# Four gathers of a block at the head of every second step of GpSimd, where two stood at the head of each step

## The chip, the cores and the metric

One core of a Trainium2 chip runs the whole kernel. The metric is the device time of one execution in microseconds (us). Three runs of the kernel before took 1965.26, 1965.68 and 1966.86 us, with a median of 1965.68 us. All tensors are float32.

## The reference, cut to what matters

1024 samples each look up 32 embedding rows of 64 numbers. Two layers of a compressed interaction network follow, and then a small MLP.

```python
e = jnp.stack([tbl_0[ids[:, 0]], ..., tbl_31[ids[:, 31]]], axis=1)   # 1024 x 32 x 64
# layer 0 and layer 1 of the interaction network, h = e at first, x0 = e always
z = jnp.einsum('bhd,bmd->bhmd', h, x0).reshape(batch, H * M, dim)
out = relu(jnp.einsum('bcd,oc->bod', z, W) + b)     # 128 outputs per layer
# layer 0: outputs 0..63 are the next h, outputs 64..127 are kept; layer 1: all 128 are kept
z = sum over dim of the kept outputs                 # 1024 x 192
y = mlp(concatenate([z, dense_ctx]))                 # 208 -> 512 -> 256 -> 1
```

## The kernel before, in words

**Blocks and steps.** The batch is worked through in 64 blocks of 16 samples. A block is two steps of 8 samples, each 8 x 64 = 512 columns wide, so there are 128 steps, called m here. The steps are written out in a body of four (c = 0, 1, 2, 3) and this body is a loop on every engine: 32 iterations, the first and the last of them (on GpSimd and SyncE the last two) written out apart. An even step (c = 0 or 2) is the first half of a block.

**What a step does.** VectorE (DVE) makes products of the replicated 64 hidden rows with rotated copies of the embeddings: `prod[1]` (L703), half of `z4` (L710), `prod[2]` (L715), `prod[3]` (L721), the other half of `z4` (L724), and, for the next step, `prod[0]` (L649), the product of layer 0. ScalarE (ACT) rounds each product of layer 1 to a short float: `zh[u]` (L466), u = 0, 1, 2 from `prod[1..3]`, u = 3, 4 from `z4`. What the rounding left out, `zl[u]`, is the product less `zh[u]`: GpSimd (POOL) computes it for u = 0, 1, 2 (L299), VectorE for u = 3 and 4 (L670). TensorE (PE) multiplies `zh[u]` with two parts of the weights (L828, L829) and `zl[u]` with one (L835), all into one bank, `out1`. In a step of c = 1 the part u = 2 has two tiles and not three.

**Order on TensorE.** Step m on TensorE is: the second half of step m-1, that is `zh` and `zl` of u = 1 and 4 and then of u = 2, with `zl[2]` last; layer 0 of step m+1 (L810, L812, which lets ScalarE replicate the hidden rows of m+1, L479); then `zh` of u = 3 and 0, `zl[3]`, the tiles that aren't split (L818), `zl[0]`. TensorE can wait only where an operand is missing: for `zl[u]` that is the wait in `lows`, one line ahead of L835.

**Order on ScalarE.** A step is: copy x of step m+2 (L448), round u = 0, round u = 3, in even steps copy the left rows (L454), `finish_l1` of m-1 (L472, waits for the last `zl[2]` matmul of m-1), round u = 1, `replicate_h0(m+1)` (L479, two instructions, waits for L812), round u = 2, round u = 4, `replicate_h1(m+1)` (L479, four instructions), in even steps `round_left` (L460), `finish_l0(m+1)` (L496).

**Order on GpSimd.** A step is `gathers(i, c)` and then `low_part` for u = 0, 1, 2 (L299). A block needs four gathers, indirect DMAs of 128 rows of 256 bytes each (L265) that GpSimd itself issues from the indices in `idx[b]`. Before them, once per block and in the even step, GpSimd waits until SyncE has written out what `emb[b]` held and until the indices are there, and counts `gather_started` up. The even step issues gathers 0 and 1, the odd step gathers 2 and 3, with no wait of its own. The block gathered is three blocks ahead. The last gathers are those of steps 120 and 121.

**SyncE** issues the other DMAs in program order. In odd steps, at the end, it waits until all four gathers of the block landed and writes `emb[b]` to a scratch tensor in HBM (L244), from which the rotated copies (L361), `xrep` (L371) and the left rows (L255) are read; ahead of that in the same step it loads the indices of a later block into `idx[b]` (L349) after a wait for the writes of the block that `idx[b]` served.

**What ties the engines.** Every product, `zh[u]`, `zl[u]` and PSUM bank here has one buffer, so a step can begin on one engine only where the last one was used up on the next: `prod[1]`, `prod[2]` and `prod[3]` of step m+1 wait for `zl[0]`, `zl[1]` and `zl[2]` of step m; `zh[u]` and `zl[u]` of m+1 wait for TensorE's `zl[u]` matmuls of m (`split_used`).

Of the kernel before, what the change touches and what calls it, by code (L numbers as in the profile page):

```python
# [31 lines left out]
LAST = STEPS - 1  # L32
# [7 lines left out]
GATHERS = FIELDS * ROWS // P  # L40
GROUP = P // ROWS
AHEAD = 3
WRITTEN = 16 * 2 * GATHERS
# [30 lines left out]
def in_parts(u, c):  # L74
    return SIZES[u] - (u == 2 and c == 1)
# [3 lines left out]
def cin_mlp(nc, ids_first, ids, first_row, tables, dense_t, w0_first, w0_second, w0l_first, w0l_second, w1, b0, b1,  # L79
            w_top1, b_top1, w_top2, b_top2, w_top3, y):  # L80
    ctx = ExitStack()
    with ctx:
# [6 lines left out]
        def sem(name):  # L89
            return ctx.enter_context(nc.semaphore(name))  # L90
# [63 lines left out]
        idx_loaded = [sem(f"idx_loaded{b}") for b in range(2)]  # L154
        gather_started = sem("gather_started")
# [3 lines left out]
        scratch_written = [sem(f"scratch_written{b}") for b in range(2)]  # L159
# [61 lines left out]
        def known(i):  # L221
            return isinstance(i, int)
# [4 lines left out]
        def is_up_to(i, c, m):  # L227
            return not known(i) or BODY * i + c <= m

        def written(b, nth):  # L230
            return nth * WRITTEN - (WRITTEN_APART if b == 0 else 0)
# [27 lines left out]
        @block.gpsimd  # L259
        def _(pool):  # L260

            def gather(b, rows, g):
                pool.indirect_dma_start(  # L265
                    out=emb[b][:, g, :], out_offset=None, in_=tables,
                    in_offset=bass.IndirectOffsetOnAxis(ap=rows[:, g:g + 1], axis=0),
                ).then_inc(gathered[b], 16)

            def known_rows(n):  # L270
                return ids_sb[:, n * GATHERS:(n + 1) * GATHERS]

            def gathers(i, c):
                n, b = i * 2 + c // 2 + AHEAD, (c // 2 + AHEAD) % 2
                if known(i) and n == AHEAD:
                    if c % 2 == 0:
                        pool.wait_ge(scratch_written[b], AHEAD // 2 * WRITTEN)
                    rows = known_rows(n)
                else:
                    if c % 2 == 0:  # L280
                        pool.wait_ge(scratch_written[b], written(b, i + (c // 2 + AHEAD) // 2))
                        pool.wait_ge(idx_loaded[b], (i + c // 2) * 16)
                        pool.sem_inc(gather_started, 1)
                    rows = idx[b]
                for g in range(c % 2 * 2, c % 2 * 2 + 2):
                    gather(b, rows, g)

            def gather_first(half, g, gathered):
                k = half * HGATHERS + g
                pool.indirect_dma_start(  # L290
                    out=emb[0][:, k, :], out_offset=None, in_=tables,
                    in_offset=bass.IndirectOffsetOnAxis(ap=idx[0][:, k:k + 1], axis=0),
                ).then_inc(gathered, 16)

            def low_part(m, u, size, product):
                pool.wait_ge(zh_made[u], m + 1)
                if not known(m) or m > 0:
                    pool.wait_ge(split_used[u], m)
                pool.tensor_tensor(zl[u][:, 0:size, :], product[:, 0:size, :], zh[u][:, 0:size, :].bitcast(F32),  # L299
                                   ALU.subtract).then_inc(zl_made[u], 1)  # L300

            def step(i, c):
                m = i * BODY + c
                if is_up_to(i, c, LAST - 2 * AHEAD):
                    gathers(i, c)
                low_part(m, 0, in_parts(0, c), prod[1])
                low_part(m, 1, in_parts(1, c), prod[2])
                low_part(m, 2, in_parts(2, c), prod[3])

            pool.wait_ge(ids_first_loaded, 16)  # L310
            pool.tensor_tensor(idx[0][:, :].rearrange("p (h g) -> p h g", g=HGATHERS),
                               ids_first_sb[:, 0:GATHERS].rearrange("p (h g) -> p h g", g=HGATHERS),
                               ids_first_sb[:, GATHERS:].unsqueeze(1).broadcast_to([P, HALVES, HGATHERS]),
                               ALU.add).then_inc(idx_made, 1)
            pool.wait_ge(idx_made, 1)
            for g in range(HGATHERS):
                gather_first(0, g, first_gathered[g])
            for g in range(HGATHERS):
                gather_first(1, g, gathered[0])
            pool.wait_ge(ids_loaded, 32)  # L320
            pool.tensor_tensor(ids_sb[:, :].rearrange("p (n g) -> p n g", g=GATHERS),
                               ids_sb[:, :].rearrange("p (n g) -> p n g", g=GATHERS),
                               first_row_sb[:, :].unsqueeze(1).broadcast_to([P, BLOCKS, GATHERS]),
                               ALU.add).then_inc(rows_made, 1)
            pool.wait_ge(rows_made, 1)
            for n in range(1, AHEAD):
                if n >= 2:
                    pool.wait_ge(first_written, WRITTEN_APART)
                    pool.wait_ge(scratch_written[0], written(0, 1))
                for g in range(GATHERS):  # L330
                    gather(n % 2, known_rows(n), g)
            for c in range(BODY):
                step(0, c)
            with pool.Fori(1, ITERS - 2) as i:
                for c in range(BODY):
                    step(i, c)
            for k in (ITERS - 2, ITERS - 1):
                for c in range(BODY):
                    step(k, c)
# [631 lines left out]
```

## Time and profile before

| what | value |
|---|---|
| median of three runs | 1965.68 us |
| the profiled execution's own time | 1966.06 us |
| its span, first to last instruction | 1964.2 us |
| TensorE busy | 1928.5 us, 98% of the span |
| VectorE busy | 1913.2 us, 97% |
| GpSimd busy | 1826.3 us, 93% |
| ScalarE busy | 1729.8 us, 88% |
| granted TensorE clock, mean | 0.999 |
| DMA traffic, mean | 185 GB/s |

Four engines are busy nearly all of the time, so the busy shares alone don't say which of them sets the pace. For that the rows below give single instructions in order of time: the start of an instruction less the end of what it needed is how long that result lay ready.

### The profile page before, as it was taken

What the parts mean: (1) busy time and instruction counts of PE and PEld (TensorE: products, weight loads), DVE (VectorE), ACT (ScalarE), POOL (GpSimd) and SP (SyncE); (2) the same over time, 40 slices, a digit from 0 to 9 for tenths busy, and PEclk for the clock granted to TensorE, in tenths of its full rate; (3) what the DMA queues carried; (4) which work ended last, traced back from release to release, by engine and by line L of the source; (5) the groups of instructions that cost most, each with busy time, mean ns of one, the idle gap of its engine ahead of it and who ended that gap; (6) DMA issues with size and microseconds to landing.
All of it is one profiled execution on the core that took longest, in us unless ns stands there. A gap on an engine that the chain in (4) does not pass through costs nothing.

```text
span 1964.2 us, 28729 instructions
## 1 busy us (share of the span) xinstructions
PE 1928.5 (98%) x7240; PEld 1361.1 (69%) x7240; DVE 1913.2 (97%) x1246; ACT 1729.8 (88%) x1959; POOL 1826.3 (93%) x646
## 2 busy tenths in 40 slices
PE   3999999999999999999999999999999999999999
PEld 1767777776776776776777777677677677677776
DVE  5999999999999999999999999999999999999995
ACT  4889899998998998998899899899899899889986
POOL 4999999999999999999999999999999999999883
PEclk9999999999999999999999999999999999999999
DMA  7987777777787777787787787787787777777730
GB/s 203 244 216 184 197 193 184 197 193 184 193 195 179 197 193 181 194 193 187 190 196 187 184 199 192 181 196 195 180 194 194 184 192 198 183 187 196 187 93 1
DMA packets 277281, 364.27 MB, mean 185 GB/s; under 512 B 116353, under 2 KB 116737, under 8 KB 277138
## 3 DMA queue, kind: packets, MB, share of 16 engines
q1 hardware_dynamic: 265298, 351.62, 72.6%
q0 software_dynamic: 8192, 8.40, 1.9%
q10 hardware_dynamic: 3776, 4.07, 0.8%
q8 instruction: 6, 0.10, 0.0%
q14 instruction: 9, 0.07, 0.0%
HBM read 347.02 MB, written 16.78 MB: 185 GB/s over the span
## 4 chain that ended last, share of the span: by engine, by line
PE 96%; issue 2%; DVE 1%; ACT 1%; DMA 0%; ACTq 0%; DVEq 0%
PE out L810 22%; PE out L835 21%; PE out L829 21%; PE out L828 21%; PE out L818 7%; PE out L812 1%; PE hrep L876 0%; ACT hrep L479 0%; DVE prod L721 0%; PE xr L876 0%; PE lz L876 0%; DVE zl L770 0%; DVE zl L670 0%; PE z L903 0%; DMA w0lb_sb<-in_w0l_second 0%
## 5 line engine op out<-in xcount | busy, mean ns | idle before, releaser
L299 POOL TENSOR_TENSOR zl<-prod,zh 128x2048 fp32r<-128x2048 f32 (+2 forms) x384 | 1581.7, 4150 | 30.6 <-ACT zh L466 20.7
L828 PE MATMUL out<-zh,w1h 128*128 128x512 f32 x1888 | 736.5, 390 | 0.8 <-ACT relu L472 0.8
L829 PE MATMUL out<-zh,w1l 128*128 128x512 f32 x1888 | 736.6, 390 | 0.0
L466 ACT ACTIVATE zh<-prod 128x2048 fp32r<-128x2048 f32 (+2 forms) x384 | 665.0, 1732 | 23.4 <-DVE prod L715 10.8
L479 ACT ACTIVATE hrep<-out,b_sb 32x512 f32<-32x512 f32 (+1 forms) x768 | 496.1, 646 | 127.5 <-PE out L812 117.5
L835 PE MATMUL out<-zl,w1h 128*128 128x512 f32 x1888 | 566.0, 418 | 0.2 <-POOL zl L299 0.2
L810 PE MATMUL out<-prod,w_sb 128*128 128x512 f32 x1024 | 463.7, 596 | 32.0 <-issue 27.1
L835 PEld LDWEIGHTS out<-zl,w1h 128*128 128x128 f32 x1888 | 354.3, 188 | 128.3 <-issue 61.5
L828 PEld LDWEIGHTS out<-zh,w1h 128*128 128x128 f32 x1888 | 354.7, 188 | 103.3 <-issue 29.9
L829 PEld LDWEIGHTS out<-zh,w1l 128*128 128x128 f32 x1888 | 354.4, 188 | 76.4
L810 PEld LDWEIGHTS out<-prod,w_sb 128*128 128x128 f32 x1024 | 194.9, 191 | 228.6 <-issue 218.7
L670 DVE TENSOR_TENSOR zl<-z,zh 128x1024 fp32r<-128x1024 f32 x256 | 312.2, 1220 | 8.3 <-ACT zh L466 5.0
L721 DVE TENSOR_TENSOR prod<-hrep,rot_high 128x2048 f32<-128x2048 f32 x128 | 292.3, 2284 | 0.0
L715 DVE TENSOR_TENSOR prod<-hrep,rot_high 128x2048 f32<-128x2048 f32 x128 | 292.3, 2284 | 0.0
L703 DVE TENSOR_TENSOR prod<-hrep,rot_low 128x2048 f32<-128x2048 f32 x128 | 292.3, 2284 | 0.0
L649 DVE TENSOR_TENSOR prod<-xr,rot_low 128x2048 f32<-128x2048 f32 x127 | 290.2, 2285 | 0.6 <-ACT xr L448 0.4
L265 POOL DMA_INDIRECT emb<-in_tables,idx x240 | 228.4, 952 | 55.2 <-issue 53.0
L466 ACT ACTIVATE zh<-z 128x1024 fp32r<-128x1024 f32 x256 | 259.9, 1015 | 3.5
L818 PE MATMUL out<-prod,w_sb 128*128 128x512 f32 x320 | 158.0, 591 | 0.1
L724 DVE TENSOR_TENSOR z<-hrep,rot_low 128x1024 f32<-128x1024 f32 x128 | 156.9, 1226 | 0.0
L710 DVE TENSOR_TENSOR z<-hrep,rot_low 128x1024 f32<-128x1024 f32 x128 | 156.9, 1226 | 0.0
L674 DVE TENSOR_REDUCE sums<-relu 128x1536 f32 (+2 forms) x66 | 112.5, 1705 | 0.0
(69 smaller groups left out, 720.9 us busy)
## 6 DMA issues: line engine op xcount, KB each, us to landing
rot_low<-fields_dram SPq DMA_DIRECT2D x512, 256.0 KB
rot_high<-fields_dram SPq DMA_DIRECT2D x512, 256.0 KB
xrep<-fields_dram SPq DMA_DIRECT2D x252, 128.0 KB
left_y<-fields_dram SPq DMA_DIRECT2D x256, 64.0 KB
left_x<-fields_dram SPq DMA_DIRECT2D x252, 64.0 KB
fields_dram<-emb SPq DMA_DIRECT2D x502, 32.0 KB
emb<-in_tables,idx POOLq DMA_INDIRECT x244
w_sb<-in_w ACTq DMA_DIRECT2D x1, 1024.0 KB
```

The source lines that it names most:

```text
L299: pool.tensor_tensor(zl[u][:, 0:size, :], product[:, 0:size, :], zh[u][:, 0:size, :].bitcast(F32), ALU.subtract).then_inc(zl_made[u], 1)
L466: act.activation(zh[u][:, 0:size, :], product[:, 0:size, :], ACT.Copy).then_inc(zh_made[u], 1)
L479: op = act.activation(hrep[j][to, :], out0[h, :], ACT.Relu, bias=b0_sb[h, :])
L670: nc.vector.tensor_tensor(zl[3 + k][:, :, :], z4[:, :, :], zh[3 + k][:, :, :].bitcast(F32), ALU.subtract).then_inc(zl_made[3 + k], 1)
L703: nc.vector.tensor_tensor(prod[1][:, :, :], repeated(hrep[0], LOW), low[:, :, :], ALU.mult).then_inc(p1_made, 1)
L715: nc.vector.tensor_tensor(prod[2][:, :, :], repeated(hrep[0], LOW), high[:, :, :], ALU.mult).then_inc(p2_made, 1)
L721: nc.vector.tensor_tensor(prod[3][:, :, :], repeated(hrep[1], LOW), high[:, :, :], ALU.mult).then_inc(p3_made, 1)
L810: nc.tensor.matmul(out0[:, :], w0_sb[:, t, :], prod[0][:, t, :], start=t == 0, stop=False)
L818: mm = nc.tensor.matmul(out1[:, :], w1_sb[:, tiles(P3, t, t + 1).start, :], prod[3][:, t, :], start=False, stop=False)
L828: nc.tensor.matmul(out1[:, :], w1h[:, k, :], zh[u][:, t, :], start=start and t == 0, stop=False)
L829: nc.tensor.matmul(out1[:, :], w1l[:, k, :], zh[u][:, t, :], start=False, stop=False)
L835: mm = nc.tensor.matmul(out1[:, :], w1h[:, FIRST[u] + t, :], zl[u][:, t, :], start=False, stop=stop and t == size - 1)
```

## The change

The four gathers of a block stand together at the head of the even step. The odd step issues none. The waits that stood ahead of gathers 0 and 1 now stand ahead of all four, at the same place in the program. The number of gathers, their indices, their order among themselves, and everything on the other engines are unchanged.

```diff
             def gathers(i, c):
                 n, b = i * 2 + c // 2 + AHEAD, (c // 2 + AHEAD) % 2
                 if known(i) and n == AHEAD:
-                    if c % 2 == 0:
-                        pool.wait_ge(scratch_written[b], AHEAD // 2 * WRITTEN)
+                    pool.wait_ge(scratch_written[b], AHEAD // 2 * WRITTEN)
                     rows = known_rows(n)
                 else:
-                    if c % 2 == 0:
-                        pool.wait_ge(scratch_written[b], written(b, i + (c // 2 + AHEAD) // 2))
-                        pool.wait_ge(idx_loaded[b], (i + c // 2) * 16)
-                        pool.sem_inc(gather_started, 1)
+                    pool.wait_ge(scratch_written[b], written(b, i + (c // 2 + AHEAD) // 2))
+                    pool.wait_ge(idx_loaded[b], (i + c // 2) * 16)
+                    pool.sem_inc(gather_started, 1)
                     rows = idx[b]
-                for g in range(c % 2 * 2, c % 2 * 2 + 2):
+                for g in range(GATHERS):
                     gather(b, rows, g)
...
             def step(i, c):
                 m = i * BODY + c
-                if is_up_to(i, c, LAST - 2 * AHEAD):
+                if c % 2 == 0 and is_up_to(i, c, LAST - 2 * AHEAD):
                     gathers(i, c)
```

## Rows read from the trace of the kernel before

**Rows 1.** The page's first part: busy time, share of the span, instructions.
```profile
PE 1928.5 (98%) x7240; PEld 1361.1 (69%) x7240; DVE 1913.2 (97%) x1246; ACT 1729.8 (88%) x1959; POOL 1826.3 (93%) x646
```

**Rows 2.** TensorE's waits, 130 to 1930 us: for whom, total us, times, longest.
```profile
PE out L828 <- ACT relu L472: 0.8, 1, 0.8
```

**Rows 3.** GpSimd's timeline, 993 to 1064 us (start, length, operation, idle before); steps 64-69.
```profile
993.34 8.10 POOL L299 TENSOR_TENSOR zl<-prod,zh 128x2048 fp32r<-128x2048 f32 x2
1001.59 0.96 POOL L265 DMA_INDIRECT emb<-in_tables,idx  x1 [0.16 <-issue]
1002.85 0.94 POOL L265 DMA_INDIRECT emb<-in_tables,idx  x1 [0.30 <-issue]
1003.81 11.49 POOL L299 TENSOR_TENSOR zl<-prod,zh 128x2048 fp32r<-128x2048 f32 x3
...
1017.68 12.64 POOL L299 TENSOR_TENSOR zl<-prod,zh 128x2048 fp32r<-128x2048 f32 x3
...
1033.10 12.63 POOL L299 TENSOR_TENSOR zl<-prod,zh 128x2048 fp32r<-128x2048 f32 x3 [0.42 <-issue]
...
1048.10 12.60 POOL L299 TENSOR_TENSOR zl<-prod,zh 128x2048 fp32r<-128x2048 f32 x3
```

**Rows 4.** TensorE's timeline: the `zl[2]` matmuls of steps 64, 65, 66, 67, 68.
```profile
1003.36 0.84 PE L835 MATMUL out<-zl,w1h 128*128 128x512 f32 x3
...
1018.54 0.62 PE L835 MATMUL out<-zl,w1h 128*128 128x512 f32 x2
...
1033.10 0.84 PE L835 MATMUL out<-zl,w1h 128*128 128x512 f32 x3
...
1047.88 0.84 PE L835 MATMUL out<-zl,w1h 128*128 128x512 f32 x3
...
1062.65 0.84 PE L835 MATMUL out<-zl,w1h 128*128 128x512 f32 x3
```

**Rows 5.** GpSimd's timeline in the first 53 us: gathers in a row.
```profile
20.93 0.94 POOL L265 DMA_INDIRECT emb<-in_tables,ids_sb  x1 [6.41 <-DMA fields_dram<-emb]
...
24.68 0.94 POOL L265 DMA_INDIRECT emb<-in_tables,ids_sb  x1 [0.30 <-issue]
34.67 0.94 POOL L265 DMA_INDIRECT emb<-in_tables,ids_sb  x1 [9.05 <-DMA fields_dram<-emb]
...
39.67 12.63 POOL L299 TENSOR_TENSOR zl<-prod,zh 128x2048 fp32r<-128x2048 f32 x3 [2.81 <-ACT zh L466]
```

**Rows 6.** GpSimd's timeline from 67 us: steps 2 and 4.
```profile
70.61 12.65 POOL L299 TENSOR_TENSOR zl<-prod,zh 128x2048 fp32r<-128x2048 f32 x3 [0.95 <-ACT zh L466]
...
101.02 12.65 POOL L299 TENSOR_TENSOR zl<-prod,zh 128x2048 fp32r<-128x2048 f32 x3
```

**Rows 7.** TensorE's timeline: the `zl[2]` matmuls of steps 2 and 4.
```profile
83.43 0.86 PE L835 MATMUL out<-zl,w1h 128*128 128x512 f32 x3
...
113.72 0.74 PE L835 MATMUL out<-zl,w1h 128*128 128x512 f32 x2
```

**Rows 8.** ScalarE's timeline from 1022 to 1033 us, from `replicate_h0(67)` to rounding u = 0.
```profile
1022.86 1.31 ACT L479 ACTIVATE hrep<-out,b_sb 64x512 f32<-64x512 f32 x2 [1.17 <-PE out L812]
...
1026.51 2.62 ACT L479 ACTIVATE hrep<-out,b_sb 32x512 f32<-32x512 f32 x4
...
1030.47 0.60 ACT L448 ACTIVATE xr<-xrep 128x512 f32<-128x512 f32 x1
1031.10 1.92 ACT L466 ACTIVATE zh<-prod 128x2048 fp32r<-128x2048 f32 x1
```

**Rows 9.** VectorE's timeline: `prod[1]` of steps 7, 11, 67 and 71.
```profile
140.64 2.29 DVE L703 TENSOR_TENSOR prod<-hrep,rot_low 128x2048 f32<-128x2048 f32 x1
...
199.61 2.29 DVE L703 TENSOR_TENSOR prod<-hrep,rot_low 128x2048 f32<-128x2048 f32 x1
...
1028.41 2.28 DVE L703 TENSOR_TENSOR prod<-hrep,rot_low 128x2048 f32<-128x2048 f32 x1
...
1087.71 2.29 DVE L703 TENSOR_TENSOR prod<-hrep,rot_low 128x2048 f32<-128x2048 f32 x1
```

**Rows 10.** All gathers from `idx` (L265), then L290's first: duration ns min/median/max; timeline.
```profile
L265 POOL DMA_INDIRECT emb<-in_tables,idx x240: 940/952/963, 67.5 to 1833.1; - x120
4.07 1.09 POOL L290 DMA_INDIRECT emb<-in_tables,idx  x1 [0.28 <-POOL idx L311]
```

**Rows 11.** Stretches: us, busy time of PE, PEld, DVE, ACT, POOL, granted clock, DMA share, GB/s.
```profile
60.00:100.00 40.00, 39.88 (x152) 28.06 (x152) 38.81 (x26) 34.90 (x41) 37.37 (x14) 1.00 0.99 243
```

**Rows 12.** TensorE's timeline: layer 0 of step 68.
```profile
1033.78 3.59 PE L810 MATMUL out<-prod,w_sb 128*128 128x512 f32 x8
```

## The prediction

> **What bounds the kernel now.** The busy shares come first: TensorE 98%, VectorE 97%, GpSimd 93%, ScalarE 88% [rows 1]. That says only that no engine has much room, so the list of waits comes next. Between 130 and 1930 us TensorE waited for another engine once, for 0.8 us [rows 2]. TensorE sets the pace. Its `zl[2]` matmuls of step 64 start at 1003.36 and those of step 68 at 1062.65 [rows 4], so an iteration of four steps takes 59.29 us. Could VectorE go faster? Early on, before TensorE has fallen behind, its `prod[1]` of steps 7 and 11 lie 58.97 us apart; later, of steps 67 and 71, 59.30 [rows 9]. So VectorE has 0.33 us of room in an iteration. GpSimd's room is the 0.42 us of idle ahead of its first subtraction of step 67 [rows 3]; ahead of the others there is about none.
>
> The question for this change is not how much GpSimd does, which stays nearly the same, but how long each `zl` has lain ready when TensorE takes it. The tightest is `zl[2]`, the last of a step's three. Its end is the end of the merged row of three subtractions [rows 3], its use the row of TensorE [rows 4]:
>
> step 65 (c=1): 1003.81 + 11.49 = 1015.30, used 1018.54, ready 3.24 us early.
> step 66 (c=2): 1017.68 + 12.64 = 1030.32, used 1033.10, 2.78 us.
> step 67 (c=3): 1033.10 + 12.63 = 1045.73, used 1047.88, 2.15 us.
> step 68 (c=0): 1048.10 + 12.60 = 1060.70, used 1062.65, 1.95 us.
>
> **The change part by part.** *Added to even steps.* Two gathers more. A gather starts 1.26 us after the one before it (1001.59 and 1002.85) [rows 3], so two more cost 2 x 1.26 = 2.52 us ahead of the three subtractions. No four in a row stand in the loop of before, but at the start they do: the first and the fourth start at 20.93 and 24.68, 1.25 us apiece [rows 5]. All 240 gathers of the loop took 940 to 963 ns; the slowest anywhere is the very first, 1.09 us [rows 10]. So the two cost between 2.50 and 2.80 us (each 0.14 longer); I take 2.52, the row of the loop.
>
> *Removed from odd steps.* From the end of `zl[2]` of step 64 (993.34 + 8.10 = 1001.44) to the first subtraction of step 65 (1003.81) is 2.37 us [rows 3]. Without gathers the next subtraction follows at once. GpSimd's own time per iteration thus grows by about 2 x (2.52 - 2.37) = 0.3 us at most, inside its 0.42 of room. It doesn't become the bound. The odd step also has no use for the gain: it only takes back what the even step lost, since GpSimd can't start before `zh[0]` is there. So `zl` of odd steps comes about when it did.
>
> *The waits.* They stay at the same instruction of the even step. GpSimd stood still for them only in the start, 6.41 and 9.05 us [rows 5], ahead of gathers that don't move. SyncE takes the gathered rows at the end of the odd step, so landings that come earlier bring nothing. I cost both at 0. The start of step 0 is covered too: two more gathers fit into the 2.81 us in which GpSimd waited for `zh` [rows 5]; without that cover they would cost 2.52 once.
>
> *What is late.* In c=2 steps 2.52 is less than 2.78: no stall, with 0.26 us over. In c=0 steps `zl[2]` is ready 1.95 us early and comes 2.52 us later. Where TensorE did wait for it, its matmul started 0.05 us after the subtraction's end (step 4: 101.02 + 12.65 = 113.67, start 113.72) [rows 6, 7]. The stall is 2.52 - 1.95 + 0.05 = 0.62 us, in every fourth step.
>
> *Does it come back each iteration?* A stall that pushes only TensorE would happen once: TensorE would then be late by 0.62 and find `zl[2]` ready ever after. It repeats if TensorE's lateness is handed to GpSimd again. I follow it. After step 64's `zl[2]`, TensorE runs without a gap to layer 0 of step 67. ScalarE waits for exactly that: `replicate_h0(67)` starts at 1022.86 after 1.17 us of idle for L812 [rows 8]. From there ScalarE is without a gap to the rounding of `zh[0]` of step 67 (1031.10 to 1033.02; the copy ahead of it starts at 1030.47) [rows 8], though VectorE's product had ended at 1028.41 + 2.28 = 1030.69 [rows 9]. GpSimd's first subtraction of step 67 starts at 1033.10, 0.08 after `zh[0]`, coming out of its idle of 0.42 [rows 3]. Then come three subtractions, the gathers, three subtractions and TensorE's `zl[2]` of step 68. In this ring nothing has slack but the 1.95 us at its end. Its length after the change:
>
> 1022.86 - 1003.36 = 19.50 (TensorE), 1033.10 - 1022.86 = 10.24 (ScalarE), 1060.70 - 1033.10 = 27.60 (GpSimd), + 2.52 + 0.05 = 59.91 us.
>
> That is longer than TensorE's own 59.29 by 0.62 us: the stall comes back in each iteration.
>
> *The sum.* Early TensorE is hardly behind: `zl[2]` of step 4 is used with the wait just seen, so the first time costs the full 2.52 us (step 2 brings 1.5 of it: 0.95 of its 2.52 vanishes in GpSimd's wait there, and 0.17 in its lead, 83.26 against 83.43) [rows 6, 7]. From step 8 to step 120, the last c=0 step with gathers, there are 29 steps of 0.62 = 18.0 us. Together 20.5 us. The profiled execution took 1966.06 us (span 1964.2 and 1.9 around it), which becomes 1986.6; against the median of 1965.7, which lies 0.4 below it, 1986.2. I forecast 1986.
>
> **The rivals.**
>
> *Half of it.* If the rounding of `zh[0]` in step 67 is really held by VectorE and not by ScalarE's own row of work, the lateness goes to GpSimd only through VectorE, which it reaches in the next iteration. The stall then comes every second time: 2.5 + 29 x 0.31 = 11.5 us, 1977. For it: VectorE's product ended only 0.41 us before the rounding started, and ScalarE's copy-to-rounding pitch could hide a wait. Against: the ScalarE rows join without a gap [rows 8].
>
> *Once only.* The buffers take it up: the 1.95 us is too short by 0.6, for the ends of subtractions on GpSimd are rough in a profile. If `zl[2]` is really free 2.6 us early, only the start's 2.5 us stay: 1968, within what can't be told from no change. Against: the 0.05 us of step 4 shows the recorded end and the real one close together.
>
> *A gather costs more in a burst.* Each 0.1 us more in a burst adds 29 x 0.1 = 2.9 us; at 0.3 us more for each of the two added it is 0.6 x 29 = 17 us more, 2003. Against: the four in a row at the start [rows 5].
>
> *Faster.* TensorE's 59.29 us contains something that GpSimd's gathers beside it cost, in odd steps, where TensorE's second half of the step before runs during the gathers. If odd steps free of gathers give TensorE back its lead until VectorE's 58.97 binds, 0.33 us in each of some 23 iterations is 7.6 us, less the start's 2.5: 1961. It would decide only if `zl[2]` of c=0 steps, too, could be 2.57 us late for nothing. TensorE without stalls [rows 2] while GpSimd did gather speaks against both.
>
> *The clock falls.* A pause in TensorE might drop it from 2.4 to 1.2 GHz for what follows. The trace: in the stretch from 60 to 100 us TensorE paused for 0.12 us in all and the granted clock stayed 1.00 [rows 11]; no pause of 0.6 us is shown in the loop with its clock. If after each of 30 stalls only the L810 group, 3.59 us [rows 12], ran at half speed, that is 108 us on top of the forecast, 2094. The Trainium skill (TensorE: Matmul & The Clock Gate, HAM oscillation) says that a kernel whose TensorE idles between groups of matmuls can fall back to the half clock at every group, so that the penalty is paid each time; by that rule the change would come out far above my forecast. As far as the row goes, the trace does not show this here.
>
> **How the numbers follow.** Stall each iteration, 0.62 us: 0.62. Half: 0.19. Once only: 0.10. Faster: 0.05. Gather bursts dearer: 0.03. Clock: 0.01. The likeliest one's own range is 0.45 to 0.80 us per iteration, 2.5 + 13.1 and 2.5 + 23.2 us, 1981 to 1992: the lower end if 0.17 us of slack hides in the ring, the upper if both added gathers are near the 1.09 us row. The range takes in the half case with the same uncertainty, from 1973, and leaves out the once-only, the faster, the dear bursts and the clock, 0.19 together. About 0.2% (3.9 us) is what a measurement of this kernel can tell from no change. Slower by more: 0.62 + 0.19 + 0.03 + 0.01 = 0.85; within: 0.10; faster: 0.05.
>
> **What would show it.** TensorE's waits get a new line, L835 (or its weight load) on GpSimd's `zl`, some 30 times in all, at c=0 steps alone, about 0.6 us each and 2.5 or less in the first. `prod[1]` of steps 67 and 71 lie 59.9 us apart. GpSimd's four gathers take 4.9 us from end of subtraction to the next. In odd steps no gather and no idle, but at c=3 a wait for `zh` stays. ScalarE's wait for L812 at the odd steps stays near 1.2 us. I am wrong if the wait is there but the period stays 59.3 (once only), if it comes every second iteration, if c=2 steps stall as well, or if TensorE's wait is for ScalarE's `zh` and not for `zl`.

## The result, and the profile after

| | before | changed |
|---|---|---|
| median | 1966.25 us (4 runs) | 1991.94 us (4 runs) |
| profiled execution, its span | 1966.06, 1964.2 us | 1991.57, 1989.7 us |
| ratio | | 1.0131 (95%: 1.0119 to 1.0143) |

The change makes the kernel 25.7 us slower, 1.3%. The forecast was slower by 20.3 us, to 1986, with a range to 1992: the direction and the place were right, the loss came out 5.4 us larger than forecast, and the result lies at the very edge of the range.

The profile page's first part and the first line of its fourth (the chain that ended last), kernel after:

```profile
PE 1940.0 (97%) x7240; PEld 1357.4 (68%) x7240; DVE 1922.0 (97%) x1246; ACT 1724.6 (87%) x1959; POOL 1825.2 (92%) x646
...
PE 74%; POOL 13%; issue 9%; DMA 2%; SPq 1%; DVE 1%; ACT 0%; POOLq 0%; ACTq 0%; DVEq 0%
```

GpSimd is busy for as long as before (1825.2 against 1826.3 us) [rows 1], so no work was added. But in the kernel before the chain ran along TensorE for 96% of the span, and GpSimd had no share that the line shows:

```profile
PE 96%; issue 2%; DVE 1%; ACT 1%; DMA 0%; ACTq 0%; DVEq 0%
```

Now it runs along GpSimd for 13% of the span. The list of waits says where. TensorE's waits after, 130 to 1930 us (for whom, total us, times, longest; the first line is its matmuls, the second its weight loads, which for each matmul are an instruction of their own):

```profile
PE out L833 <- POOL zl L297: 13.0, 29, 0.5
PEld out L833 <- POOL zl L297: 28.6, 48, 0.9
```

Before, the same stretch had one wait, for ScalarE [rows 2]. Now there are 29 of matmuls for GpSimd's `zl` (L833 after is L835 before). The two lines overlap in time and are not to be added. Of the 48 waits of weight loads, 29 stand at the same places. The other 19 stand ahead of `zl[1]` of the same c=0 steps and last 0.2 us or less; no matmul is listed as waiting there, and TensorE waits for GpSimd's `zl[2]` later in the same step anyway. Steps 66 to 68 on GpSimd, kernel after (start, length, operation):

```profile
1033.92 12.65 POOL L297 TENSOR_TENSOR zl<-prod,zh 128x2048 fp32r<-128x2048 f32 x3
1047.50 12.65 POOL L297 TENSOR_TENSOR zl<-prod,zh 128x2048 fp32r<-128x2048 f32 x3 [0.93 <-ACT zh L464]
1060.30 0.96 POOL L265 DMA_INDIRECT emb<-in_tables,idx  x1 [0.16 <-issue]
...
1064.06 0.94 POOL L265 DMA_INDIRECT emb<-in_tables,idx  x1 [0.30 <-issue]
1065.02 24.10 POOL L297 TENSOR_TENSOR zl<-prod,zh 128x2048 fp32r<-128x2048 f32 x6
```

At c=0 the head takes 1065.02 - 1060.15 = 4.87 us, where it took 2.37 [rows 3]. The row of six holds the subtractions of steps 68 and 69 without a gap: the odd step gives back what the even one lost and nothing more. Ahead of step 67 GpSimd now idles for 0.93 us for `zh`, which had been 0.42.

TensorE's timeline after, the `zl[2]` matmuls of steps 4, 64, 67 and 68:

```profile
116.30 0.96 PE L833 MATMUL out<-zl,w1h 128*128 128x512 f32 x3 [0.46 <-POOL zl L297]
...
1017.63 0.96 PE L833 MATMUL out<-zl,w1h 128*128 128x512 f32 x3 [0.47 <-POOL zl L297]
...
1062.27 0.84 PE L833 MATMUL out<-zl,w1h 128*128 128x512 f32 x3
...
1077.73 0.96 PE L833 MATMUL out<-zl,w1h 128*128 128x512 f32 x3 [0.42 <-POOL zl L297]
```

Steps 64 and 68 (c=0) lie 60.10 us apart, against 59.29 before [rows 4]; each waits, and step 67 (c=3) does not. Another thing is in these rows: the three matmuls take 0.96 us where TensorE had waited and 0.84 where it hadn't.

VectorE's `prod[1]` of steps 67 and 71, after, are 60.10 us apart as well, against 59.30 [rows 9]:

```profile
1042.65 2.28 DVE L701 TENSOR_TENSOR prod<-hrep,rot_low 128x2048 f32<-128x2048 f32 x1
...
1102.75 2.28 DVE L701 TENSOR_TENSOR prod<-hrep,rot_low 128x2048 f32<-128x2048 f32 x1
```

**Where the time went.** Over steps 40 to 111 an iteration takes 60.09 us on the average, 0.79 more than the 59.30 before. From step 4 to step 120 that is 29 x 0.79 = 22.9 us. Step 4's `zl[2]` matmuls start at 116.30 instead of 113.72 [rows 7], 2.58 us later. Together 25.5, and the spans differ by 25.5.

### The profile page after: what moved, and what is told of

It reads as the page before. It is cut to its first block, busy times and chain, and to the rows that moved or that the text cites. A ratio compares the mean times of both kernels' runs of the same rounds, so it can differ in the third digit from the quotient of the medians.

```text
span 1989.7 us, 28729 instructions
## 1 busy us (share of the span) xinstructions
PE 1940.0 (97%) x7240; PEld 1357.4 (68%) x7240; DVE 1922.0 (97%) x1246; ACT 1724.6 (87%) x1959; POOL 1825.2 (92%) x646
## 4 chain that ended last, share of the span: by engine, by line
PE 74%; POOL 13%; issue 9%; DMA 2%; SPq 1%; DVE 1%; ACT 0%; POOLq 0%; ACTq 0%; DVEq 0%
PE out L808 19%; PE out L833 17%; PE out L826 15%; PE out L827 15%; POOL zl L297 11%; PE out L816 6%; POOL emb L265 2%; PE out L810 1%; DMA idx<-ids_sb 1%; SPq L359 0%; PE hrep L874 0%; DMA emb<-in_tables,ids_sb 0%; DMA emb<-in_tables,idx 0%; DMA fields_dram<-emb 0%; SPq L255 0%
## 5 line engine op out<-in xcount | busy, mean ns | idle before, releaser
L833 PE MATMUL out<-zl,w1h 128*128 128x512 f32 x1888 | 570.8, 421 | 14.0 <-POOL zl L297 14.0
L833 PEld LDWEIGHTS out<-zl,w1h 128*128 128x128 f32 x1888 | 350.0, 188 | 155.7 <-issue 61.5
L265 POOL DMA_INDIRECT emb<-in_tables,idx x240 | 227.5, 948 | 63.8 <-issue 61.0
L470 ACT ACTIVATE relu<-out,b_sb 128x512 f32<-128x512 f32 x128 | 88.0, 688 | 51.5 <-PE out L833 32.7
```

Source lines behind the costliest of these rows:

```text
L833: mm = nc.tensor.matmul(out1[:, :], w1h[:, FIRST[u] + t, :], zl[u][:, t, :], start=False, stop=stop and t == size - 1)
```

## The experiments

Eleven kernels were run. Each time stands beside runs of the kernel before of the same series (1966.42, 1966.57 and 1966.33 us). The length of an iteration and its legs are averages over 18 iterations, worked out from starts and ends in each trace.

**Theory.** The stall is at `zl[2]` of c=0 steps and comes back in each iteration through a ring: TensorE from there to layer 0 of step c=3, ScalarE to `zh[0]` of c=3, GpSimd's three subtractions, its gathers, its three subtractions of c=0, and TensorE again. **Rivals.** Each block gathered together costs its share, wherever it stands; TensorE is stalled once only; it is VectorE, not ScalarE, that hands the lateness on.

### Which of the two even steps

The edits are shown against the kernel before, cut to the lines that matter. The waits and `gather_started` stand ahead of gather 0, wherever it is.

```diff
+AT_HEAD = ((0, 1, 2, 3), (), (0, 1), (2, 3))    # c0_only: gathers at the head of c = 0, 1, 2, 3
+AT_HEAD = ((0, 1), (2, 3), (0, 1, 2, 3), ())    # c2_only
...
-                for g in range(c % 2 * 2, c % 2 * 2 + 2):
+                for g in AT_HEAD[c]:
                     gather(b, rows, g)
```

> Four gathers stand together only at c=0 steps; the blocks of c=2 keep two and two. Theory (the stall is at zl[2] of c=0 steps alone, in a ring through TensorE, ScalarE and GpSimd): the whole loss stays, an iteration of 60.1 us, 1990 to 1992 us, since the gathers at c=2 stand outside the ring. Rival (each block that is gathered together costs its share): half the loss, 1979.

Measured: 1991.25 us, ratio 1.0127 (1.0110 to 1.0144), an iteration of 60.10 us. Half of the moves give 24.8 us, nearly the whole loss.

> Four gathers stand together only at c=2 steps. Theory: zl[2] of c=2 steps lay ready 2.78 us early in the kernel before, and 2.5 fits into it: an iteration stays at 59.3 us, and only the start costs up to 1.5 us in step 2: 1966 to 1968. Rival (each block costs its share): 1979.

Measured: 1968.24 us, ratio 1.0011 (1.0002 to 1.0021), an iteration of 59.32 us. The other half costs 1.8 us, a little over the 1968 that was expected at most. Most of it is in the start: from 130 us on, TensorE's matmuls had no more than one wait for GpSimd. Their list of waits there (c2_only):

```profile
PE out L830 <- ACT relu L474: 0.8, 1, 0.8
PE out L837 <- POOL zl L301: 0.4, 1, 0.4
```

The rest is the 0.02 us an iteration, 0.6 us in all. At c=2 `zl[2]` is ready 0.26 us before its first matmul starts, as the prediction had it, but this was nothing to spare: the weight load of that matmul starts 0.22 us ahead of it, behind the same wait for `zl[2]`, so it came at the last moment, and in some iterations a few hundredths of a us late.

So the price hangs on the step, not on the number of gathers that stand together. The rival of a share for each block falls.

### How many

```diff
+AT_HEAD = ((0, 1, 2), (3,), (0, 1, 2), (3,))    # three_one
+AT_HEAD = ((), (0, 1, 2, 3), (), (0, 1, 2, 3))  # odd: the waits move with gather 0
```

> Three gathers at the head of even steps, one at the head of odd steps. Theory (a threshold of 1.95 us at c=0): one more gather is 1.26 us late and fits, so TensorE never waits after the start, which costs 1.3 us once: 1967 to 1968. Rival (the loss grows with the gathers moved): half the loss, 1979.

Measured: 1967.03 us, ratio 1.0003 (0.9994 to 1.0013), an iteration of 59.30 us; at c=0 `zl[2]` is still ready 0.65 us early. One gather more at c=0 is free and two cost 25 us.

> All four gathers of a block, with their waits, at the head of odd steps, none in even steps. Theory: zl[2] lay ready 3.24 us early at c=1 and 2.15 at c=3, and at c=3 part of the 2.5 us goes into GpSimd's idle time of 0.42 there, and the steps before are 2.4 us early; so no stall in the loop, an iteration of 59.3 us and some 1.5 us at the start: 1966 to 1968. Rival (four gathers together cost TensorE or the queues something wherever they stand): as the changed kernel, 1990 or so.

Measured: 1968.25 us, ratio 1.0010 (1.0001 to 1.0020), an iteration of 59.30 us; `zl[2]` is ready 1.5 us early at c=1 and 0.5 at c=3. All four gathers can stand together, at the other head. The start costs more than three_one's: TensorE's `zl[2]` of step 3 waits.

### The slope inside the ring and outside it

Against the changed kernel, cut:

```diff
+        spare = sb("spare", [P, 112], I32)          # behind relu
...
             def step(i, c):
+                if c == 0 and is_up_to(i, c, LAST - 2 * AHEAD):   # delay_c2: c == 2
+                    for part in (slice(0, 56), slice(56, 112)):
+                        pool.tensor_tensor(spare[:, part], ids_sb[:, part], ids_sb[:, part], ALU.add)
                 low_part(m, 0, in_parts(0, c), prod[1])
```

> The changed kernel, with two small additions of 128x56 integers to a spare tile on GpSimd ahead of the subtractions of c=0 steps, d us of work in each (d read from the trace, some 0.5). Theory (GpSimd between the gathers and zl[2] of c=0 lies in the ring): an iteration grows by all of d, and the time by 30 d, some 15 us over the changed kernel: 2007. Rival (TensorE is stalled once and the loss comes from elsewhere): as the changed kernel, 1992.

Measured: 2008.61 us, ratio 1.0211 (1.0194 to 1.0228), an iteration of 60.67 us.

> The changed kernel, with the same two additions ahead of the subtractions of c=2 steps. Theory: c=2 is outside the ring, zl[2] lies ready 0.9 us early there in the changed kernel, and GpSimd idles 0.9 us ahead of c=3: no cost, 1992, up to 0.5 us more for the start. Rival (GpSimd's total work binds): as with the additions at c=0, 2007.

Measured: 1993.90 us, ratio 1.0140 (1.0123 to 1.0157), an iteration of 60.17 us. GpSimd's timeline in delay_c2, steps 66 and 67:

```profile
1034.26 0.52 POOL L307 TENSOR_TENSOR spare<-ids_sb 128x56 int32<-128x56 int32 x2
1034.73 12.67 POOL L298 TENSOR_TENSOR zl<-prod,zh 128x2048 fp32r<-128x2048 f32 x3
1047.91 12.66 POOL L298 TENSOR_TENSOR zl<-prod,zh 128x2048 fp32r<-128x2048 f32 x3 [0.51 <-ACT zh L468]
```

GpSimd's idle ahead of step 67 shrinks from 0.93 to 0.51 us: the additions at c=2 are paid out of idle time. At c=0 the same additions make the head 5.35 instead of 4.86 us, 0.49 more. The two kernels differ in nothing but the step of the additions, and by 0.50 us an iteration, 14.7 us in all: at c=0 each microsecond counts once per iteration. delay_c2 was still 2.0 us over the changed kernel, more than the 0.5 expected, and delay_c0's iteration 0.58 longer for additions of 0.49. Both had the spare tile, which led to the last experiment below.

### Who hands the lateness on

Against the changed kernel; before_swap is the same edit to the kernel before:

```diff
             def step(i, c):                      # ScalarE; swap_c3
-                if not first and is_up_to(i, c, LAST - 2):
+                if c not in (3,) and not first and is_up_to(i, c, LAST - 2):
                     copy_x(m + 2, b)
                 round_split(m, 0, in_parts(0, c), p1_made, prod[1])
+                if c in (3,) and not first and is_up_to(i, c, LAST - 2):
+                    copy_x(m + 2, b)
```

> The changed kernel, but on ScalarE at c=3 steps the rounding of zh[0] stands ahead of the copy of x instead of behind it. Theory (TensorE's lateness reaches GpSimd through ScalarE's own row of work): the ring is shorter by the copy's 0.63 us until VectorE's product holds the rounding, some 0.5 us later than before at most: an iteration of 59.6 to 59.7 us and 12 to 15 us less in all, 1977 to 1981. Rival (it is VectorE's product that holds the rounding): no gain, 1992.

Measured: 1975.88 us, ratio 1.0049 (1.0033 to 1.0066), an iteration of 59.56 us: 16.1 us of the 25.7 come back. ScalarE's timeline in swap_c3, from `replicate_h0(67)`:

```profile
1028.08 1.31 ACT L477 ACTIVATE hrep<-out,b_sb 64x512 f32<-64x512 f32 x2 [1.17 <-PE out L812]
...
1034.99 0.68 ACT L494 ACTIVATE relu<-out,b_sb 64x512 f32<-64x512 f32 x1
1035.80 1.92 ACT L464 ACTIVATE zh<-prod 128x2048 fp32r<-128x2048 f32 x1
```

and VectorE's product that it rounds:

```profile
1033.48 2.28 DVE L703 TENSOR_TENSOR prod<-hrep,rot_low 128x2048 f32<-128x2048 f32 x1
```

The leg from `replicate_h0` to GpSimd's first subtraction is 9.71 us instead of 10.24. The rounding now starts 0.04 us after VectorE's product (1035.76), so beyond these 0.54 us VectorE holds it. In the changed kernel it was ScalarE's own row of work.

> The kernel before with ScalarE's rounding of zh[0] ahead of the copy of x at c=3 steps. Theory (the ring is the bound only in the changed kernel; in the kernel before TensorE alone is): an iteration stays at 59.30 us and the time at 1966, within 1 us. Rival (the exchange in ScalarE's order is a gain of its own, in any kernel): as much faster as it made the changed kernel, 1951.

Measured: 1965.91 us, ratio 0.9999 (0.9989 to 1.0008), an iteration of 59.30 us. The exchange is worth 16 us in the one kernel and nothing in the other: with two gathers at c=0 the ring has slack, and TensorE alone is the bound.

### Does a stall cost more than the lateness?

Against the kernel before, cut:

```diff
+AT_HEAD = ((0, 1, 2), (3,), (0, 1, 2), (3,))
...
+                if c == 0 and is_up_to(i, c, LAST - 2 * AHEAD):
+                    for k in range(3):           # three_four: range(4), 28 columns each
+                        part = slice(k * 37, (k + 1) * 37)
+                        pool.tensor_tensor(spare[:, part], ids_sb[:, part], ids_sb[:, part], ALU.add)
```

Here `spare` stands behind all other tiles, so that it moves none.

> Three gathers at the head of even steps and one at odd steps, with three small additions of 128x37 integers ahead of the subtractions of c=0 steps (some 0.74 us in all, to be read from the trace), so that the head of c=0 takes about 4.35 us against 4.86 in the changed kernel and 2.37 before. What is asked: does a stall of TensorE cost more than the lateness itself? Theory (once stalled, TensorE's row of work after the wait is 0.14 us longer, so a stall that has begun keeps itself going): an iteration takes 60.09 - (4.86 - 4.35) = 59.58 us. Rival (the stall costs the lateness alone, and 0.18 us of the changed kernel's iteration is something else of its four gathers): 59.40 to 59.45 us.

> As the one before, with four additions of 128x28 integers (some 0.92 us), the head of c=0 at about 4.53 us. Theory (a stall costs 0.14 us over the lateness): an iteration of 60.09 - (4.86 - 4.53) = 59.76 us. Rival (the lateness alone): 59.60 to 59.63 us.

Measured: 1976.58 and 1980.94 us, ratios 1.0052 (1.0035 to 1.0069) and 1.0074 (1.0057 to 1.0091), iterations of 59.60 and 59.75 us. These hit the first theory's numbers and prove nothing by it. The heads came out shorter than assumed, 4.25 and 4.40 us, and with them that theory gives 59.48 and 59.63. The missing 0.12 is GpSimd itself. In the changed kernel it waited for `zh` in 500 to 1500 us; in three_three its list of waits over that stretch has no such line:

```profile
POOL emb L267 <- issue: 31.1, 135, 0.3
```

The additions had used up its idle time, and it became the bound in both; the period can't tell the two apart. What does tell is a single leg, from the start of `zl[2]` of c=0 to the start of `replicate_h0` at c=3, in which TensorE works without a gap: 19.50 us in before, c2_only, three_one, odd and before_swap, where it did not wait for `zl[2]`; 19.64 in the changed kernel, c0_only, swap_c3, three_three and three_four, where it did. In the first part of it, from `zl[2]` to layer 0, it is 0.68 against 0.80. (The kernels with the tile behind `relu` stand apart, with longer legs: 19.57 in before_shifted below, without the wait, 19.68 in delay_c0 and delay_c2, with it.) The extra is the same after the short waits of swap_c3 as after the long ones. In swap_c3 (and three_three) the list names no wait of a matmul at all, since the matmul ahead is still running when `zl[2]` comes; the weight loads show it (swap_c3):

```profile
PEld out L835 <- POOL zl L297: 11.1, 29, 0.4
```

So the extra belongs to having waited. Most of it can be seen in the rows. The weight loads of the `zl[2]` matmuls, step 64 in the kernel before and step 68 in the changed one:

```profile
1003.13 0.64 PEld L835 LDWEIGHTS out<-zl,w1h 128*128 128x128 f32 x3
...
1077.73 0.53 PEld L833 LDWEIGHTS out<-zl,w1h 128*128 128x128 f32 x3 [0.84 <-POOL zl L297]
```

Without a wait the first load starts 0.23 us ahead of its matmul here (1003.36 [rows 4]; 0.22 on the average), under the matmul before. After a wait both are recorded at 1077.73, and the first matmul takes 0.50 us in place of 0.39: the load no longer runs ahead of it. That is 0.11 of the 0.14 us. No run changed this alone, so it is read from rows and not shown by an experiment.

### Where the tiles lie

```diff
         relu = sb("relu", [P, 1 + HALVES, SC])
+        spare = sb("spare", [P, 112], I32)        # nothing reads or writes it
```

> The kernel before with a tile of 128x112 integers that nothing uses, put between relu and the weights, which moves all later tiles by 448 bytes a partition. In both kernels with additions, TensorE's two middle steps of an iteration were 0.09 us longer than in the changed kernel. Theory (where the tiles lie changes TensorE's pace): an iteration of 59.38 to 59.45 us and 1969 to 1970. Rival (it came from the additions on GpSimd): 59.30 and 1966.

Measured: 1973.13 us, ratio 1.0035 (1.0022 to 1.0047), an iteration of 59.52 us: slower by 6.8 us, more than expected, for a tile that nothing uses. TensorE's groups over 500 to 1500 us, before:

```profile
L829 PE MATMUL out<-zh,w1l 128*128 128x512 f32 x994 | 387.8, 390 | 0.0
L828 PE MATMUL out<-zh,w1h 128*128 128x512 f32 x994 | 387.7, 390 | 0.0
L835 PE MATMUL out<-zl,w1h 128*128 128x512 f32 x991 | 297.0, 418 | 0.0
```

and before_shifted:

```profile
L830 PE MATMUL out<-zh,w1l 128*128 128x512 f32 x991 | 388.0, 391 | 0.0
L829 PE MATMUL out<-zh,w1h 128*128 128x512 f32 x990 | 387.7, 392 | 0.0
L836 PE MATMUL out<-zl,w1h 128*128 128x512 f32 x991 | 297.9, 419 | 0.0
```

No wait is new; single matmuls are 1 to 2 ns longer and fewer of them fit. So delay_c0 and delay_c2 may be compared with each other, both having the tile at that place, but with the changed kernel only within some 0.1 us an iteration. Why the place matters was not tried.

## Why the prediction was right or wrong, point by point

*TensorE sets the pace, 59.29 us.* Right: before_swap shortens ScalarE's leg and gains nothing, and before_shifted, whose matmuls are 1 to 2 ns longer with no wait that is new, is slower at once.

*Two gathers more at c=0 are 2.52 us.* Nearly: the head grew from 2.37 to 4.86, 2.49 us.

*No gain in odd steps, no stall at c=2.* Right: at c=2 of the changed kernel `zl[2]` is ready 0.96 us early, and GpSimd goes from c=0 into c=1 without idling. The 0.26 us left over at c=2, though, were none, as c2_only showed: 0.22 of them belong to the weight load.

*The waits cost nothing.* Right: no wait of GpSimd for a DMA is new in the loop.

*The stall is at `zl[2]` of c=0 and nowhere else, and comes back in each iteration through ScalarE.* Right and shown for the matmuls: c0_only, c2_only, and swap_c3 against before_swap. The list gives the waits 0.4 to 0.5 us and not the 0.6 of the prediction, because it counts from the end of the matmul ahead, which overlaps the next one when there is no wait.

*The ring is 59.91 us.* This is the step that failed, a term of the sum that was too small. Measured, with the numbers of the sum beside it: TensorE 19.64 (19.50), ScalarE 10.25 (10.24), GpSimd 30.15 (30.12), the last wait 0.05 (0.05), together 60.09. Of the 0.18 us missing, 0.14 is TensorE's leg, which I took from a kernel in which TensorE had not waited. A matmul group that begins after a wait takes longer, and the rows ahead of the prediction showed it: step 4's first two matmuls took 0.74 us after their wait [rows 7], step 65's two 0.62 without one [rows 4]. I read only the 0.05 us to the start from it. The rest is 0.03 in GpSimd's leg. 29 iterations of 0.18 are 5.2 us, nearly the whole miss of 5.4.

*2.5 us at the start.* Right by this pair of profiles, 2.58, but the pair is not that exact: in before_swap, whose gathers are those of the kernel before, step 4's `zl[2]` matmuls start at 114.59, 0.87 us later than in the kernel before. That 2.5 was hit to 0.1 us is in part luck.

*The rivals.* Half of it: 0.31 us an iteration, measured 0.79. Once only: the period did not stay. Dearer gathers in a burst: the four start 1.25 us apart. Faster: from `zl[2]` of step 64 to that of step 67 TensorE takes 44.64 us (1017.63 to 1062.27), where it took 44.52 (1003.36 to 1047.88 [rows 4]), so it gains nothing. The clock: the granted clock is 1.00 over 1000 to 1100 us, a stretch with two of the waits, while TensorE paused in it:

```profile
1000.00:1100.00 100.00, 99.11 (x370) 69.00 (x369) 99.07 (x64) 87.63 (x99) 94.72 (x37) 1.00 0.76 186
```

It stayed at its level of 2.4 GHz. The Trainium skill (TensorE: Matmul & The Clock Gate, HAM oscillation) says that pauses between groups can cost the full clock at every group; the pauses here, 0.4 to 0.5 us in an iteration of 60, do not show it.

*The range.* Its upper end stood at 0.80 us an iteration, and 0.79 was measured. It had been built from dearer gathers, and another term filled it.

## What to carry to other kernels

Where several engines run at over 90%, ask of a moved piece of work how long each result behind it lies ready before it is used, and find the smallest: up to that a delay is free (one gather here), beyond it each further part is paid. Whether it is paid once or in every iteration is answered by following the lateness along rows without idle until it comes back to the engine that was late; then add up the ring, and take the legs that follow a wait from rows that followed a wait. For TensorE, count how long a result lies ready up to the weight load of its first matmul, which here starts 0.22 us ahead of the matmul. The free places are found in the same table: the same four gathers cost 25 us at c=0, 2 us at the head of c=2 or of odd steps.

## What the runs showed of the hardware that I had not expected

TensorE's group after a wait is longer by itself: three `zl[2]` matmuls 0.96 us against 0.84, and 0.14 us in all until ScalarE starts `replicate_h0` of c=3, the same after every length of wait seen here. The weight load that starts 0.22 us ahead of its matmul in a row without waits starts with it after a wait. And an unused tile of 448 bytes a partition, which moves the weights and all later tiles, made the kernel before 6.8 us slower (59.52 against 59.30 us an iteration) with no wait that is new. In a kernel this tight, an experiment that adds a tile must add it behind all the others.
